# Sums of the expert layer kept in rows of 608 for all sixteen batches, with late adds into the output

### What does this kernel compute?

```python
xn = layernorm(x)                                # x: [16, 1024, 256]
key, value, query = xn @ Wk.T + bk, xn @ Wv.T + bv, xn @ Wq.T + bq
kp = tanh(key @ Wkp.T + bkp) * phase_scale       # qp likewise from query
mem_re = cumsum(value * cos(kp)); mem_im = cumsum(value * sin(kp))   # in chunks of 64 tokens
retr = (mem_re * cos(qp) + mem_im * sin(qp)) / sqrt(256)
attn = xn + layernorm(retr, ln_g, ln_b) @ Wo.T + bo

gate = sigmoid(xn @ Wr.T)                        # 8 experts
vals, ids = top_k(gate.transpose(0, 2, 1), 128)  # 128 tokens for each expert and batch
Q, K, V = split(xn[ids] @ Wqkv, 3)               # per expert, 128 columns each
Q, K = rope(Q, ids), rope(K, ids)                # first 64 columns turned by the token's angles
A = softmax(where(ids_q >= ids_k, Q @ K.T / sqrt(128), -inf))
ffn = zeros.at[ids].add(((A @ V) * vals) @ Wo_ffn)
return x + attn + ffn
```

### Which lines change?

All sixteen batches are worked in one order, eight phases of sixteen units. A table row is 608 floats (256 of xn, 96 angles, 256 of sum), without the blank part, for every unit; the part scattered back is the second half, 304 floats. All 32 halves of the output are copied into the table, 12 of them during the attention and 20 after it; the zeros that were written there are gone. `PLAIN_EXPERTS` says for each batch how many experts add in SBUF and scatter to the table (109 units in all); the last one to three units of twelve batches (19 units) add into the output in HBM, after the batch's sums have been copied there. These 16 copies of 1 MB start one by one as their batch's last plain unit has landed, from unit 79 to unit 124. The angles are copied into the table half the size and at a later step. The result of a unit gets sixteen slots and semaphores, so that a gather waits for the scatter 16 units back, and an add waits for the add to the same batch 16 units back.

```diff
--- before.py
+++ after.py
@@ -54,16 +54,18 @@
 ZERO_ONE = float(np.uint32(0x3F800000).view(np.float32))
 SCALE = float(HP) ** -0.5
 EXPERT_UNITS = NB * E
-FIRST = 11
-FIRST_UNITS = FIRST * E
-ROW = 2 * GROW
-SLOTS = 14
+ROW = GROW + D
+PART = ROW // 2
+SLOTS = NB
 AHEAD = 6
-AHEAD_LATER = 8
-PHASES = 2 * E if FIRST < NB else E
-SUM_AT = 2 * GROW - D
-CLEARED = 2 * 9
-COPY_SPAN = EXPERT_UNITS - 8 - (FIRST_UNITS - FIRST)
+SUM_AT = GROW
+PLAIN_EXPERTS = (7, 8, 6, 7, 8, 6, 7, 6, 7, 8, 6, 7, 8, 6, 7, 5)
+COPY_ORDER = sorted(range(NB), key=lambda b: (PLAIN_EXPERTS[b] - 1) * NB + b)
+COPY_SEMS = 6
+
+
+def adds(n):
+    return n // NB >= PLAIN_EXPERTS[n % NB]
 
 
 def build(nc, x, Wk, bk, Wv, bv, Wq, bq, Wkp, bkp, Wqp, bqp, phase_scale, ln_g, ln_b, Wo, bo, Wr, Wqkv, Wfo,
...
@@ -267,28 +267,24 @@
 
         def unit_phase(n):
 
-            if n < FIRST_UNITS:
-                return n // FIRST, n % FIRST
-            return E + (n - FIRST_UNITS) // (NB - FIRST), (n - FIRST_UNITS) % (NB - FIRST)
+            return n // NB, n % NB
 
         def unit_slot(n):
 
-            if n < FIRST_UNITS:
-                return wide[:, n % SLOTS * ROW:(n % SLOTS + 1) * ROW]
-            j = n - FIRST_UNITS
-            place = (FIRST_UNITS + j // 2) % SLOTS * 2 + j % 2
-            return wide[:, place * GROW:(place + 1) * GROW]
+            return wide[:, n % SLOTS * ROW:(n % SLOTS + 1) * ROW]
+
+        def batch_copied(b):
+
+            c = COPY_ORDER.index(b)
+            return copied[c % COPY_SEMS], 16 * (c // COPY_SEMS + 1)
 
         def unit_gathered(n):
 
-            if n < FIRST_UNITS:
-                return gathered[n % SLOTS], 16 * (n // SLOTS + 1)
-            j = n - FIRST_UNITS
-            return gathered_later[j % SLOTS], 16 * (j // SLOTS + 1)
+            return gathered[n % SLOTS], 16 * (n // SLOTS + 1)
 
         def unit_scattered(n):
 
-            return scattered[n % 8], 16 * (n // 8 + 1)
+            return scattered[n % 16], 16 * (n // 16 + 1)
 
         by_half = "b (h p t) d -> (b h) p t d"
         x_halves = x.rearrange(by_half, h=2, p=P)
...
@@ -307,7 +303,6 @@
 
             def copy_batch(b, j):
                 sp.dma_start(out_blocks[b], x_blocks[b]).then_inc(x_copied[j], 16)
-                sp.dma_start(xn_batches[b][:, D:SUM_AT], rope).then_inc(rope_in, 16)
 
             for h in range(2):
                 load_x(h, h)
@@ -319,23 +314,13 @@
                 load_x(h, h)
             copy_batch(0, 0)
 
-            def clear(h):
-                sp.dma_start(xn_halves[h][:, :, SUM_AT:ROW], zero_row[:, :].unsqueeze(1).to_broadcast([P, TPH, D])
-                             ).then_inc(zeros_in, 16)
-
             def begin_sum(h):
                 sp.wait_ge(y_added[h % 2], 16 * (h // 2 + 1))
-                if h >= CLEARED:
-                    sp.wait_ge(zeros_in, 16 * (2 * NB - CLEARED))
                 sp.dma_start(xn_halves[h][:, :, SUM_AT:ROW], out_halves[h]).then_inc(sums_set, 16)
 
             def step(k, m, s):
-                if m % 4 == 1 and has(s, 8, UNITS):
-                    if s == 9 or s is None:
-                        sp.wait_ge(zero_set, 1)
-                    clear(CLEARED + 2 * (k - 1) + m // 4)
-                if s is not None and has(s, UNITS - 10, UNITS - 3):
-                    begin_sum(s - (UNITS - 10))
+                if s is not None and has(s, UNITS - 15, UNITS - 3):
+                    begin_sum(s - (UNITS - 15))
                 if s == UNITS:
                     for half in range(2):
                         sp.wait_ge(lg_out[half], 32 * NB)
@@ -356,6 +341,8 @@
                     b = 2 * k + m // 4
                     sp.wait_ge(x_copied[m // 4 % 2], 16 * k + 16)
                     copy_batch(b + 2, m // 4 % 2)
+                if m % 4 == 2 and has(s, 0, UNITS):
+                    sp.dma_start(xn_batches[2 * k + m // 4][:, D:SUM_AT], rope).then_inc(rope_in, 16)
                 if m % 2 == 1 and has(s, 1, UNITS):
                     half = m // 2 % 2
                     b = 2 * k + m // 4
@@ -367,7 +354,7 @@
             run_steps(sp, step)
             sp.wait_ge(xn_done, 2 * UNITS)
             sp.dma_start(w_fo, Wfo.rearrange("e j d -> j e d")).then_inc(wfo_in, 16)
-            for h in range(7, 2 * FIRST):
+            for h in range(12, 2 * NB):
                 begin_sum(h)
             for j in range(4):
                 sp.wait_ge(xn_out[j], 16 * NB // 2)
@@ -380,12 +367,16 @@
                 sp.dma_start(w_qkv[:, e, :, 0:3 * HP], Wqkv[e].rearrange("(h p) j -> p h j", p=P)
                              ).then_inc(ffn_in, 16)
 
-            for c in range(2 * FIRST):
-                landed, count = unit_scattered(max(FIRST_UNITS - FIRST + c // 2,
-                                                   FIRST_UNITS - FIRST + c * COPY_SPAN // (2 * FIRST)))
+            for c, b in enumerate(COPY_ORDER):
+                landed, count = unit_scattered((PLAIN_EXPERTS[b] - 1) * NB + b)
                 sp.wait_ge(landed, count)
-                sp.dma_start(out_halves[c], xn_halves[c][:, :, SUM_AT:ROW]).then_inc(sums_out, 16)
-            sp.wait_ge(sums_out, 32 * FIRST)
+                if c >= COPY_SEMS:
+                    landed, count = batch_copied(COPY_ORDER[c - COPY_SEMS])
+                    sp.wait_ge(landed, count)
+                sp.dma_start(out[b], xn_batches[b][:, SUM_AT:ROW]).then_inc(batch_copied(b)[0], 16)
+            for b in COPY_ORDER[NB - COPY_SEMS:]:
+                landed, count = batch_copied(b)
+                sp.wait_ge(landed, count)
 
 
         @block.tensor
...
@@ -1052,14 +1039,14 @@
                                             ).then_inc(xg_lo_done, 1)
                 if 0 <= n < EXPERT_UNITS:
                     q, i = unit_phase(n)
-                    if i in (1, 3) and q + 1 < PHASES:
+                    if i in (1, 3) and q + 1 < E:
                         split_lo(2 * q + 2 + i // 2)
                 if n >= 3:
                     dve.wait_ge(denom_done, n - 2)
                     nc.vector.reciprocal(row_scale[:, u % 2:u % 2 + 1], denom[:, :]).then_inc(scale_done, 1)
                     dve.wait_ge(xp_mm, n - 2)
                     dve.wait_ge(scale_done, n - 2)
-                    if n - 3 < FIRST_UNITS:
+                    if not adds(n - 3):
                         row_sums = unit_slot(n - 3)[:, SUM_AT:ROW]
                         nc.vector.scalar_tensor_tensor(out=row_sums, in0=ps[6 + u % 2][:, 0:D],
                                                        scalar=row_scale[:, u % 2:u % 2 + 1], in1=row_sums,
...
@@ -1169,51 +1153,45 @@
             for j in range(2):
                 pool.wait_ge(y_added[j], 16 * NB)
             pool.wait_ge(rope_in, 16 * NB)
-            pool.wait_ge(zeros_in, 16 * (2 * NB - CLEARED))
-            pool.wait_ge(sums_set, 32 * FIRST)
+            pool.wait_ge(sums_set, 32 * NB)
             pool.wait_ge(retr_done, UNITS)
-            pool.wait_ge(ids_done, 2)
+            pool.wait_ge(ids_done, 1)
 
             def gather(u):
-                if u >= FIRST_UNITS:
-                    j = u - FIRST_UNITS
-                    landed, count = unit_scattered(FIRST_UNITS - SLOTS + j // 2 if j < 2 * SLOTS else u - 2 * SLOTS)
+                if u >= SLOTS:
+                    landed, count = unit_scattered(u - SLOTS)
                     pool.wait_ge(landed, count)
-                elif u >= FIRST:
-                    landed, count = unit_scattered(u - FIRST)
-                    pool.wait_ge(landed, count)
-                table, rows = (row_ids, xn_rows) if u < FIRST_UNITS else (pair_ids, xn_pairs)
                 nc.gpsimd.indirect_dma_start(
-                    out=unit_slot(u), out_offset=None, in_=rows,
-                    in_offset=bass.IndirectOffsetOnAxis(ap=table[:, u:u + 1].bitcast(U32), axis=0)
+                    out=unit_slot(u), out_offset=None, in_=xn_rows,
+                    in_offset=bass.IndirectOffsetOnAxis(ap=row_ids[:, u:u + 1].bitcast(U32), axis=0)
                 ).then_inc(unit_gathered(u)[0], 16)
 
             for n in range(-AHEAD, EXPERT_UNITS + 3):
                 if n == 0:
-                    pool.wait_ge(pair_ids_done, 2)
-                if n + AHEAD < FIRST_UNITS:
+                    pool.wait_ge(part_ids_done, 1)
+                if n + AHEAD < EXPERT_UNITS:
                     gather(n + AHEAD)
-                if FIRST_UNITS <= n + AHEAD_LATER < EXPERT_UNITS:
-                    gather(n + AHEAD_LATER)
                 behind = n - 3
                 if behind >= 0:
                     pool.wait_ge(xp_done, behind + 1)
-                    if behind < FIRST_UNITS:
-                        nc.gpsimd.indirect_dma_start(
-                            out=xn_pairs, out_offset=bass.IndirectOffsetOnAxis(
-                                ap=pair_ids[:, behind:behind + 1].bitcast(U32), axis=0),
-                            in_=unit_slot(behind)[:, GROW:ROW], in_offset=None).then_inc(scattered[behind % 8], 16)
```

(56 more changed lines are left out.)

### What did one profiled run look like?

How to read it: one execution, slowest core, us unless ns; L and a number is a source line. 1 busy time by engine, 2 the same in 40 slices (tenths; PEclk the granted TensorE clock), 3 DMA queues, 4 the chain that set the end, 5 groups by cost and what they waited for, 6 DMA issues and landing times.

```text
span 974.9 us, 17198 instructions
## 1 busy us (share of the span) xinstructions
PE 857.8 (88%) x4708; PEld 715.6 (73%) x4708; DVE 878.4 (90%) x2341; ACT 709.5 (73%) x1631; POOL 741.7 (76%) x754
## 2 busy tenths in 40 slices
PE   8789999999999999999996204999999999999892
PEld 7567777777777777777775104999999999988781
DVE  5799999999999999999998995999999999998782
ACT  6899999999999999999984102666666666666561
POOL 3478898999999999989888304677777777788885
PEclk9999999999999999999997556999999999999997
DMA  9677778877898778978767934566666666777785
GB/s 342 210 208 209 190 193 229 239 202 176 217 250 217 184 190 229 248 189 210 179 133 220 288 118 149 164 204 202 202 200 197 200 197 193 248 185 179 172 174 92
DMA packets 105766, 195.62 MB, mean 201 GB/s; under 512 B 8393, under 2 KB 80610, under 8 KB 105442
## 3 DMA queue, kind: packets, MB, share of 16 engines
q0 software_dynamic: 30208, 93.61, 41.5%
q1 hardware_dynamic: 73858, 99.64, 31.4%
q10 hardware_dynamic: 1632, 1.57, 0.5%
HBM read 114.97 MB, written 132.25 MB: 254 GB/s over the span
## 4 chain that ended last, share of the span: by engine, by line
PE 24%; DVE 16%; issue 3%; DMA 3%; POOL 3%; ACT 2%; DVEq 0%; SPq 0%; POOLq 0%; ACTq 0%
PE kq_banks L545 9%; PE bank L573 3%; PE proj_banks L561 3%; DMA out_x<-wide,row_ids 3%; PE bank L578 2%; DVE x_sb L781 2%; DVE top L779 2%; PE bank L551 2%; DVE tanhs L1019 2%; DVE found L976 2%; POOL out_x L1210 2%; PE kq_banks L568 1%; POOL wide L1186 1%; DVE xn_split L1008 1%; PE kq_banks L425 1%
## 5 line engine op out<-in xcount | busy, mean ns | idle before, releaser
L425 PE MATMUL kq_banks<-xn_split,w_split 128*128 128x512 f32 x768 | 194.5, 402 | 1.9 <-DVE frac L822 1.9
L545 PE MATMUL kq_banks<-xn_split,w_split 128*128 128x386 f32 x768 | 169.8, 357 | 0.2 <-ACT sq_area L740 0.2
L425 PEld LDWEIGHTS kq_banks<-xn_split,w_split 128*128 128x128 f32 x768 | 139.6, 188 | 31.3 <-issue 2.7
L892 DVE TENSOR_TENSOR_SCAN w_nat<-bank,wide 128x1024 f32<-128x1024 bf16 x64 | 146.2, 2285 | 0.0
L1186 POOL DMA_INDIRECT wide<-xn_rows,row_ids x88 | 88.0, 1000 | 73.6 <-DVE row_ids L985 41.1
L461 PE MATMUL proj_banks<-wo_c,retr 128*128 128x257 f32 x496 | 135.8, 400 | 8.0 <-DVE row_area L810 4.4
L545 PEld LDWEIGHTS kq_banks<-xn_split,w_split 128*128 128x128 f32 x768 | 131.3, 193 | 0.6 <-ACT sq_area L740 0.6
L444 PE MATMUL bank<-xn_split,w_split 128*128 128x512 f32 x384 | 106.9, 414 | 21.2 <-DVE wide L864 21.2
L1202 POOL DMA_INDIRECT xn_rows<-wide,pair_ids x88 | 90.8, 1031 | 33.7 <-issue 24.4
L444 PEld LDWEIGHTS bank<-xn_split,w_split 128*128 128x128 f32 x384 | 67.8, 189 | 64.9 <-DVE wide L864 53.2
L461 PEld LDWEIGHTS proj_banks<-wo_c,retr 128*128 128x128 f32 x496 | 87.2, 196 | 15.5 <-issue 4.5
(11 more groups left out here) (149 smaller groups left out, 2300.4 us busy)
## 6 DMA issues: line engine op xcount, KB each, us to landing
out_x<-row_area POOLq DMA_DIRECT2D x64, 512.0 KB, 7.2
x_sb<-in_L_attn_x SPq DMA_DIRECT2D x32, 512.0 KB, 4.3
xn_rows<-row_area SPq DMA_DIRECT2D x32, 512.0 KB, 3.5
xn_rows<-rope_rows SPq DMA_DIRECT2D x16, 768.0 KB, 9.8
xn_rows<-out_x SPq DMA_DIRECT2D x22, 512.0 KB, 9.8
out_x<-xn_rows SPq DMA_DIRECT2D x22, 512.0 KB
xn_rows<-zero_row SPq DMA_DIRECT2D x14, 512.0 KB, 10.3
row_area<-in_L_ffn_Wqkv SPq DMA_DIRECT2D x8, 384.0 KB, 6.2
```

Of the source, the lines that this page charges most:

```text
L425: mm = pe.matmul(bank[:, :], w_split[:, n, c, wp, f * P:(f + 1) * P], part[:, j, c, :], start=(g + c == 0), stop=(g + c == 3))
L545: mm = pe.matmul(ps[1][:, 0:QW], xg_split[:, n % 2, xpart, c * P:(c + 1) * P], w_cur[:, q % 2 * 2 + c, wp, :], start=(g + c == 0), stop=(g ...
L892: nc.vector.tensor_tensor_scan(memory[:, :, :].rearrange("p n t -> p (n t)"), restart, bound[:, :, :].rearrange("p n t -> p (n t)"), 0.0, ...
```

### What were the times without the change?

| | before |
|---|---|
| median of 3 runs | 976.51 us (975.77 to 976.64) |
| the profiled execution | 976.92 us, its span 974.9 us |
| busy share of the span | TensorE 88%, VectorE 90%, ScalarE 73%, GpSimd 76% |
| hardware queue q1 (plain copies and loads) | 99.64 MB, 31.4% of the 16 DMA engines' span |
| software queue q0 (GpSimd's: gathers, scatters, adds) | 93.61 MB, 41.5% |
| DMA issue of GpSimd, 88 scatters to the table (L1202) | 1031 ns mean |
| DMA issue of GpSimd, 40 adds to the output (L1210) | 1599 ns mean |
| copies of the output into the table (`xn_rows<-out_x`) | 22 of 512 KB, 9.8 us from issue to landing |
| zeros into the table (`xn_rows<-zero_row`) | 14 of 512 KB, 10.3 us |

### What was predicted before the run?

TensorE was to bound all 128 units: 612.89 + 122 x 2.63 = 933.8, then 7.9 and about 3 to 944.7, add and tail (1.56 + 9.0) to 955.2, plus 1.6: 956.8. Predicted 957 us, range 949 to 968.

### What happened to the run time?

New time over old: 0.985, so faster.

The changed kernel takes 961.91 us (median of 4 runs, 959.36 to 964.36) against 976.58 us (975.77 to 977.17): a ratio of 0.985, 95% interval 0.9822 to 0.9878, or 14.7 us less. The profiled execution took 961.02 us, its span is 958.4 us against 974.9 before.

The account below looks back on a forecast made before the run.

Parts of the forecast that it names:

- Faster, by some 20 us, 957 us, 949 to 968: Whole kernel: 957 us, 8 chances in 10 for 949 to 968; faster 0.93, same 0.02, slower 0.05.
- The chain runs through the adds and their landings: Last 40 units before the change: chain through GpSimd's adds and landings, one of 4.77 us; TensorE at 45.30 of 50 us.
- Neither landings nor GpSimd should bind: Expert units after the change: 21 of 40 adds gone, the other 19 at least sixteen units, 42 us, behind their waits.
- All 128 units could keep TensorE's pace: Expert projections: 2.63 us apart throughout, so 122 x 2.63 us from unit 5 at 612.89 to unit 127.
- I count nothing: Attention, before the expert units: losing 7 MB of zeros was given no gain; the start should hold.
- 933.8 us forecast: Start of the last projection, unit 127: 612.89 + 122 x 2.63, if the projection at 612.89 is unit 5.
- The end, 21.4 us from the last projection to the end of the span: After unit 127 starts: three steps (7.9), about 3 for scaling and issue, add and tail (1.56 + 9.0), to 955.2.
- 1.6 was added: Whole kernel: measured time taken as about 1.6 us over the profiled span, giving 956.8 us.
- A share of 0.39 on top of 0.61: DMA engines, 50 units (131 us): 16.8 MB of copies want 51 us; about full, gathers six units ahead absorb most.
- The strongest way to a slower kernel, 983 us: Expert units: gathers and adds queue behind the copies, half of 51 us shows, 957 + 26 = 983; slower has 0.05.

### Why the prediction came out near, and which of its steps failed

**The measured outcome and its causes.** The kernel became 14.7 us faster (976.58 to 961.91 us, ratio 0.985, 0.9822 to 0.9878), for three reasons. The largest: GpSimd has 21 accumulating DMAs less to issue. Such an add costs it 1.6 us where a scatter costs 1.03, and a unit with an add costs it 3.17 us against TensorE's 2.62. It falls behind, its gathers come late, and TensorE stalls (a projection starts more than 3.1 us behind the one before, instead of 2.62). With all 40 adds of the kernel before issued as plain writes, waits unchanged, the issue took 1.02 us, every stall behind the stage's start went and the time fell from 975.56 to 966.32 us (ratio 0.9896, 0.9856 to 0.9935). Between the two traces this part is 6.4 us of stalls. The second, 4.6 us between the traces: with all sixteen batches in one order, the experts' weights are split 14 times on ScalarE and VectorE behind the first pair, not 30, and each time a projection starts some 0.33 us late; with them split twice again, the changed kernel took 966.38 instead of 962.53 us. The third, 3.8 us: the angle copies no longer delay the first loads of x; with that alone changed the kernel before took 972.44 instead of 975.56 us (ratio 0.9953, 0.9928 to 0.9979). The three don't simply add up: with the weights split twice the stalls shrank from 3.1 to 1.1 us.

**Faster, by some 20 us, 957 us, 949 to 968: the direction and the range held.** The gain was 14.7 us, and 961.9 us is 4.9 above the forecast. Several errors in the sum offset each other, so that it came this near is in part luck; the prediction rightly looked for the gain in the adds, but not in what they cost GpSimd.

**"The chain runs through the adds and their landings": the landings failed, GpSimd stood.** In the kernel before each add waited for the landing of the one five units back, and the chain of waits had landings of up to 5.46 us in it. With each expert's adds going to a table of its own, and a wait of ten units instead of five, nothing changed (0.9994, 0.9971 to 1.0017). Those waits had long been met: the add issued at 898.65 us had landed at 903.42, and the one that waited for it was issued at 914.98. The median landing of an add was 4.0 us, and five units took GpSimd 5 x 3.17 = 15.9. From the first add to the last GpSimd was never idle for more than 0.31 us between its issues.

**"Neither landings nor GpSimd should bind" after the change: failed for GpSimd.** The prediction looked at waits and not at GpSimd's time for a unit. Even a plain unit takes it 0.96 + 1.00 to 1.04 us and twice 0.30 us between, 2.56 to 2.60 of TensorE's 2.62 us, so the 0.57 us of each remaining add is hardly won back. By the end gathers are issued late, as this stretch of the changed kernel's GpSimd shows:

```profile
915.04 1.61 POOL L1183 DMA_INDIRECT out_x<-wide,row_ids  x1 [0.31 <-issue]
916.95 1.00 POOL L1164 DMA_INDIRECT wide<-xn_rows,row_ids  x1 [0.30 <-issue]
918.25 1.59 POOL L1183 DMA_INDIRECT out_x<-wide,row_ids  x1 [0.31 <-issue]
920.15 0.97 POOL L1164 DMA_INDIRECT wide<-xn_rows,row_ids  x1 [0.30 <-issue]
```

and TensorE waits for the gather of 920.15 us:

```profile
922.86 1.30 PE L536 MATMUL kq_banks<-xn_split,w_split 128*128 128x386 f32 x6
927.12 1.29 PE L536 MATMUL kq_banks<-xn_split,w_split 128*128 128x386 f32 x6
```

4.26 us apart instead of 2.62. With the 19 remaining adds as plain writes the changed kernel took 956.48 us, some 4 to 5 us less, and had no such gap.

**"All 128 units could keep TensorE's pace", 122 x 2.63 us: the pace was mis-sized.** From the sixth to the last projection the changed kernel took 934.93 - 609.15 = 325.8 us, 2.67 a unit, 4.9 us above 122 x 2.63. The splitting of weights (12 slow units, 2.9 to 3.0 us behind the one before) makes 4.1 us and the two stalls 2.3; the plain units, 0.01 us shorter, take some of it back. The kernel before had slow units too, 29 of them over the whole stage against 14; the sum saw neither what they cost nor that the change halves their number.

**"I count nothing" for the first stage: failed, by 3.8 us.** The first projection moved from 598.36 to 594.58 us. The prediction counted nothing for the 7 MB of zeros that go, and it was not these: the angle copies of 768 KB stood among the first loads of x. The load of its fifth half, issued at 15.65 us, took 11.9 us to land; with only the angles moved it was issued at 13.76 and took 9.2. VectorE stood idle for 2.0 us before its first work on that half, and behind it TensorE for 2.18 us, after which its granted clock fell to 0.50 (1.2 GHz) from 30 to 32 us; with the angles late it stayed at 1.00. How the other 2 us divide between that clock and the waits isn't shown. The rest of the start held: the table's five further copies were issued until 556.9 us, the others until 548.0 before, and the first gather, at 588.77, waited for VectorE's choice of tokens and not for them. The 3.8 us and the error of the pace cancel in the start of the last projection, 933.8 us forecast and 934.93 measured.

**The end, 21.4 us from the last projection to the end of the span: 23.5 measured.** The sum let the work end with the last add. But the last of the sixteen copies of 1 MB waits until the last scatter to the table has landed: it is issued at 942.48 us, and the DMA engines are busy until 949. In a second execution of the changed kernel the last add was issued 0.9 us later (945.77 for 944.91), the last copy 3.3 us later (945.78), and the span ended 3.5 us later (961.9 for 958.4). So there the end followed the copy, a path that the sum didn't have. The measured median also lies 3.5 us over the profiled span, where 1.6 was added.

**The copies crowd the DMA engines: the size was right, the harm came only through late gathers.** A share of 0.39 on top of 0.61 was forecast; it was 0.97 from 850 to 900 us, and TensorE was busy for 49.79 of 50 us there. With plain writes for the adds the share was 0.95 and no unit stalled. Yet gathers took longer to land under the crowd, a median of 6.0 us from 850 to 925 us against 3.6 from 620 to 800. TensorE stood idle for 1.48 us before the late gather had landed; 2.4 us sooner, it would have come in time. So by this estimate the remaining stalls need both, a GpSimd that lags and full DMA engines; no run here has fewer copies, and this half isn't shown. The strongest way to a slower kernel, 983 us, didn't come.

### What carries over to other kernels?

When an engine issues DMAs for each unit of work, add up its issue times and the gaps between them and compare the sum with the unit's time on the bottleneck: an engine that the page shows 76% busy can be full, and a landing that the chain of waits names need not have held anything: compare the time it landed with the time it was needed. Where work is regrouped, count what is done once per group, for the bottleneck pays for it even on other engines. A transfer that nobody needs yet shouldn't stand before the first loads.

### What did the runs show of the hardware that was not expected?

- An indirect DMA of 128 rows keeps GpSimd busy for 0.96 to 1.0 us as a gather, 1.03 us as a scatter and 1.59 us as an accumulating scatter, with 0.30 us between two issues. The extra 0.57 us belongs to the accumulation: the same rows of the same size, written, took 1.02 us. The Trainium skill, "DMA: Bandwidth & Descriptors", section "Issuing engines are not separate DMA queues", calls the time to start a DMA usually small relative to the DMA; here it was 1.0 us of a gather's 3.8 us to landing, and since the DMAs overlap and their issues don't, the issues set the pace.
- The DMA engines at a share of 0.95 to 0.97, 306 to 317 GB/s, didn't slow units whose gathers were issued in time, though the gathers then took a median of 6.0 us to land instead of 3.6.
